# Reordered top-k entry and attention exits in a five-stage transformer kernel

**Profile.** One profiled execution on the slowest core, in us unless ns is written; L12 is line 12 of the kernel. 1 busy time (PEld: TensorE's weight loads), 2 busy tenths in 40 slices (PEclk: granted clock), 3 DMA queues, 4 the chain that ended last, 5 costly groups with the idle time before them and its releaser, 6 DMA issues. The chain is left out here.

```text
span 2175.6 us, 22777 instructions
## 1 busy us (share of the span) xinstructions
PE 1652.4 (76%) x7564; PEld 1194.2 (55%) x7564; DVE 1563.7 (72%) x2676; ACT 1177.7 (54%) x2058; POOL 494.1 (23%) x366
## 2 busy tenths in 40 slices
PE   5579887964969977874787988797487897887078
PEld 2368655633647755641555865564255685665054
DVE  5379776787478977768557978677846896766864
ACT  3147464474736636546563746455654573744646
POOL 5220101511540000421172010060144100033107
PEclk9779898787888989877886999887797898987578
DMA  7330200020041200003015020001103202001000
GB/s 292 97 97 11 88 1 6 20 97 30 5 108 53 80 15 1 5 20 116 10 37 122 12 91 1 5 20 58 68 0 88 75 11 87 1 1 58 0 11 6
DMA packets 33851, 103.60 MB, mean 48 GB/s; under 512 B 9115, under 2 KB 17629, under 8 KB 30254
## 3 DMA queue, kind: packets, MB, share of 16 engines
q1 hardware_dynamic: 32672, 99.07, 14.8%
q10 hardware_dynamic: 1053, 3.01, 0.4%
HBM read 67.27 MB, written 9.31 MB: 35 GB/s over the span
## 5 line engine op out<-in xcount | busy, mean ns | idle before, releaser
L836 DVE TENSOR_TENSOR probsT<-ring,probsT 128x512 fp32r<-128x512 f32 (+3 forms) x512 | 322.8, 637 | 119.5 <-ACT probsT L830 118.2
L830 ACT ACTIVATE probsT<-ring 128x512 fp32r<-128x512 f32 (+3 forms) x512 | 284.8, 558 | 212.9 <-PE ring L805 211.4
L805 PE MATMUL ring<-columns_sb,probs 128*128 128x128 f32 x1856 | 313.8, 286 | 62.0 <-ACT probs L1507 31.9
L950 POOL TENSOR_TENSOR probsT<-probs,probsT 128x512 fp32r<-128x512 f32 x224 | 291.3, 1300 | 184.8 <-ACT probsT L1340 168.1
L805 PEld LDWEIGHTS ring<-columns_sb,probs 128*128 128x128 f32 x1856 | 232.1, 145 | 144.7 <-DVE probsT L836 46.3
L1353 ACT ACTIVATE probs<-scores,nmax 128x1024 f32<-128x1024 f32 (+7 forms) x256 | 236.7, 925 | 81.5 <-DVE nmax L1588 81.5
L1588 DVE TENSOR_REDUCE nmax<-scores 128x1 f32<-128x1024 f32 (+7 forms) x256 | 252.3, 987 | 19.2 <-PE scores L1170 13.4
L505 POOL TENSOR_TENSOR st<-st,exponents 128x8 f32<-128x8 f32 (+2 forms) x36 | 53.9, 1501 | 818.1 <-DVE st L1868 378.2
L818 PE MATMUL context<-probsT,v_pad 128*128 128x512 f32 x448 | 200.6, 448 | 0.0
L1340 ACT ACTIVATE probsT<-probs 128x512 fp32r<-128x512 f32 x224 | 141.5, 632 | 88.1 <-PE context L1217 51.0
L821 PE MATMUL context<-probsT,v_pad 128*128 128x512 f32 x448 | 171.5, 384 | 3.1 <-DVE probsT L836 3.1
(11 more groups left out here) (400 smaller groups left out, 3652.0 us busy)
## 6 DMA issues: line engine op xcount, KB each, us to landing
region<-kept_m_hi SPq DMA_DIRECT2D x4, 2304.0 KB, 11.8
region<-kept_e_hi SPq DMA_DIRECT2D x4, 2048.0 KB, 9.3
region<-kept_m_lo SPq DMA_DIRECT2D x4, 1536.0 KB, 6.6
a_gate<-in_gateT SPq DMA_DIRECT2D x12, 512.0 KB, 3.5
halves<-in_gateT SPq DMA_DIRECT2D x12, 512.0 KB, 4.4
q_late<-q SPq DMA_DIRECT2D x16, 256.0 KB, 4.1
region<-kept_e_lo SPq DMA_DIRECT2D x4, 1024.0 KB, 4.8
region<-region SPq DMA_DIRECT2D x12, 256.0 KB, 4.5
```

The costliest lines, as they stand in the source:

```text
L805: ins = nc.tensor.transpose(R[k % 2][:, chunk(a)], probs[:, x % 2, a, chunk(j)], ident[:])
L830: nc.scalar.activation(probsT[:, 0, m % SPLIT, w:HALF], R[k % 2][:, w:HALF], ACT.Copy)\
L836: nc.vector.tensor_tensor(probsT[:, 1, m % SPLIT, w:HALF], R[k % 2][:, w:HALF], f(probsT[:, 0, m % SPLIT, w:HALF]), ALU.subtract).then_inc ...
L950: nc.gpsimd.tensor_tensor(probsT[:, 1, n % SPLIT, :], hidden[:, n % 3, :], f(probsT[:, 0, n % SPLIT, :]), ALU.subtract)\
```

**Starting point.**

| what | before |
|---|---|
| median of 3 runs | 2178.32 us (2176.24 to 2183.63) |
| profiled execution, its own time | 2177.43 us |
| span of its trace | 2175.6 us |
| TensorE products busy | 1652.4 us (76%) |
| VectorE busy | 1563.7 us (72%) |
| ScalarE busy | 1177.7 us (54%) |
| GpSimd busy | 494.1 us (23%) |
| mean granted TensorE clock | 0.841 of full speed |

**Task.**

```python
def reference(x, ...):
    h = tok(x)                                   # A: (gamma * (q k^T)) v, output projection, prelu
    h = h + rel_attention(layernorm(h))          # B: 4 heads of 16, relative positions, softmax over 1024 keys
    h = h + causal_swiglu_moe(layernorm(h))      # C: causal attention with rope, x = x + y @ wo.T
                                                 # M: rmsnorm, router, 2 of 8 SwiGLU experts
    h = h + cosine_topk_attention(layernorm(h))  # D: unit vectors, cos_sim, top 64 of 1024, softmax, value mix
    h = h + gelu_moe(layernorm(h))               # E: 2 of 8 GELU experts
    return h

# stage D
value = einsum('bnd,ed->bne', x, W) + b
normed_x = x / maximum(norm(x), EPS)
cos_sim = einsum('bnd,bmd->bnm', normed_x, normed_x)
topk_vals, topk_inds = top_k(cos_sim, 64)
attn_sparse = zeros_like(cos_sim).at[..., topk_inds].set(topk_vals)
out = softmax(attn_sparse) @ value
```

**Modification.** In the entry of D, VectorE makes the unit vectors before the normalised x; TensorE transposes them first, into the context banks, and the normalised x second, into the ring banks. Split and stack are made in halves, and scores begin with three of the four pieces. The value projection of D and that of the next sequence's A run behind the eight score rows; the low part of D's values is made while the next power is computed. In the exits of B and C, `exit_sum` of the first half comes one tile earlier, its spread two tiles later, its scaling two tiles later and its projection behind the loop. The weights of the second half are made behind the loop, and its scaling goes inside the first half's normalisation. Filler products are fewer: 4 and 6 become 3 and 3 at B's exit, sixteen become three ahead of C's scores, 4 become 2 at C's exit. Each half of the router's products follows its own transposes.

```diff
                     def tail_b(j):
-                        if j == 3:
+                        if j == 5:
                             exit_spread("B", 0)
-                        elif j == 5:
-                            pe.wait_ge(sem("padded"), 5)
-                            exit_out("B", 0, wout_b[:], D + 1)
 
                     AB.tensor(pe, scores_b, ..., tail=tail_b)
+                    pe.wait_ge(sem("padded"), 5)
+                    exit_out("B", 0, wout_b[:], D + 1)
                     exit_spread("B", 1)
                     exit_out("B", 1, wout_b[:], D + 1)
-                    keep_busy(4)
+                    keep_busy(3)
                     turn_half(0, 1)
-                    keep_busy(6)
+                    keep_busy(3)
                     turn_half(1, 2)
...
                     pe.wait_ge(sem("padded"), 7)
-                    for n in range(12, 16):
-                        pe.wait_ge(sem("C_rope"), n)
-                        keep_busy(4)
+                    pe.wait_ge(sem("C_rope"), 13)
+                    keep_busy(3)
                     pe.wait_ge(sem("C_rope"), 16)
                     def tail_c(j):
-                        if j == 3:
+                        if j == 5:
                             exit_spread("C", 0)
-                        elif j == 5:
-                            exit_out("C", 0, wo_c[:], D)
 
                     AC.tensor(pe, scores_c, ..., tail=tail_c)
+                    exit_out("C", 0, wo_c[:], D)
                     exit_spread("C", 1)
                     exit_out("C", 1, wo_c[:], D)
-                    turn_half(0, 3)
-                    keep_busy(4)
-                    turn_half(1, 4)
+                    keep_busy(2)
                     for j in range(2):
+                        turn_half(j, 3 + j)
                         pe.wait_ge(sem("M_fm"), 2 * j + 1)
                         for c in range(4 * j, 4 * j + 4):
                             ins = mm(R[0][:, c * E:(c + 1) * E], fm[0:D, chunk(c)], router[:], start=True, stop=True)
...
+                    pe.wait_ge(sem("D_unit_x"), 2)
+                    if more:
+                        pe.wait_ge(sem("A_split"), 2)
+                    for c in range(NC):
+                        ins = nc.tensor.transpose(C[c // 4][:, chunk(c % 4)], work[:, chunk(c)], ident[:])
+                        if c % 4 == 3:
+                            ins.then_inc(sem("D_turned_unit"), 1)
                     pe.wait_ge(sem("normalised"), 5)
-                    turn(f_tok, sem("x_turned"))
-                    pe.wait_ge(sem("D_fm"), 1)
-                    by_token(R[0], fm, w_d[:], D + 1, D, sem("D_v"))
-                    pe.wait_ge(sem("D_unit_x"), 2)
                     for c in range(NC):
-                        ins = nc.tensor.transpose(S[0][:, chunk(c)], work[:, chunk(c)], ident[:])
-                    ins.then_inc(sem("D_turned_unit"), 1)
-                    if more:
-                        value_tokens(pe)
-                    pe.wait_ge(sem("D_unit_split"), 2)
-                    pe.wait_ge(sem("D_unit_hi"), 1)
+                        ins = nc.tensor.transpose(R[c // 4][0:D, chunk(c % 4)], f_tok[:, c, :], ident[:])
+                    ins.then_inc(sem("x_turned"), 1)
+                    pe.wait_ge(sem("D_unit_split"), 3)
 
                     def every_row():
+                        pe.wait_ge(sem("D_fm"), 2)
+                        by_token(R[0], fm, w_d[:], D + 1, D, sem("D_v"))
+                        if more:
+                            value_tokens(pe)
                         pe.wait_ge(AD.s("scores_used"), NC)
...
                     def scores_d(n):
+                        if n == 1 and more:
+                            pe.wait_ge(sem("A_split"), 3)
+                        if n == NC // 2:
+                            pe.wait_ge(sem("D_unit_split"), 4)
...
# ScalarE, entry of D
+                    for j in range(2):
+                        act.wait_ge(sem("D_turned_unit"), j + 1)
+                        copy(d_hi[:, half(j)], C[j][:]).then_inc(sem("D_unit_hi"), 1)
                     act.wait_ge(sem("x_turned"), 6)
-                    copy(fm[0:D, :], S[0][0:D, :]).then_inc(sem("D_fm"), 1)
-                    act.wait_ge(sem("D_v"), 1)
-                    copy(v_d[:, :, 0:D], ...).then_inc(sem("D_v_hi"), 1)
-                    act.wait_ge(sem("D_turned_unit"), 1)
-                    copy(d_hi, S[0][:]).then_inc(sem("D_unit_hi"), 1)
-                    if more:
-                        copy_values(act)
+                    for j in range(2):
+                        copy(fm[0:D, half(j)], R[j][0:D, :]).then_inc(sem("D_fm"), 1)
                     for x in range(NC):
                         act.wait_ge(AD.s("scores"), x + 1)
                         fn(probs[:, x // 4, x % 4, :], S[x % 2][:], ACT.Copy, accum_out=sums[:, x:x + 1])
+                    act.wait_ge(sem("D_v"), 1)
+                    copy(v_d[:, :, 0:D], ...).then_inc(sem("D_v_hi"), 1)
+                    if more:
+                        copy_values(act)
...
# VectorE, exits of B (those of C alike)
-                                if j == 2:
+                                if j == 1:
                                     exit_sum("B", 0)
-                                elif j == 4:
-                                    exit_weights("B", 1)
+                                elif j == 6:
                                     exit_scaled("B", 0)
...
                         step(v.tensor_tensor(h[:, part], C[j][:, 0:256]..., f_tok[:, part], ALU.add))
+                        if not j:
+                            exit_scaled("B", 1)
...
+                    exit_weights("B", 1)
+                    exit_sum("B", 1)
                     into_causal(0)
-                    exit_sum("B", 1)
-                    exit_scaled("B", 1)
...
# VectorE, entry of D
-                    scaled(f_tok[:], xc[:], roots[:, 0]).then_inc(sem("normalised"), 1)
                     step(v.tensor_scalar(unit, roots[:, 1], 1e-12, None, ALU.max))
                     step(v.reciprocal(unit, unit))
                     step(v.tensor_tensor(unit, unit, roots[:, 0], ALU.mult))
                     for r in range(2):
                         scaled(twice[:, :, r, :], xc[:], unit).then_inc(sem("D_unit_x"), 1)
+                    scaled(f_tok[:], xc[:], roots[:, 0]).then_inc(sem("normalised"), 1)
                     if more:
                         split_keys(dve, next_tokens)
-                    dve.wait_ge(sem("D_v_hi"), 1)
-                    v.tensor_tensor(v_d[:, :, D:P], ...).then_inc(sem("D_v_lo"), 1)
-                    dve.wait_ge(sem("D_unit_hi"), 1)
-                    v.tensor_tensor(d_lo, S[0][:], f(d_hi), ALU.subtract)...
-                    v.scalar_tensor_tensor(d_stack, f(d_hi), parts[:, 0:1], S[0][:], ALU.mult, ALU.add)...
+                    for j in range(2):
+                        dve.wait_ge(sem("D_unit_hi"), j + 1)
+                        v.tensor_tensor(d_lo[:, half(j)], C[j][:], f(d_hi[:, half(j)]), ALU.subtract)...
+                    for j in range(2):
+                        unit_stack(j)
...
-                    power(v.tensor_scalar(bases[:, 0], above, 1e-12, None, ALU.max))
+                    power(v.tensor_scalar(bases[:, 0], above, 1e-12, None, ALU.max), values_split)
```

More of the change, by code:

```diff
@@ L1468, in _ @@
                         round_tokens(act, next_tokens)
+                    for j in range(2):
+                        act.wait_ge(sem("D_turned_unit"), j + 1)
+                        copy(d_hi[:, half(j)], C[j][:]).then_inc(sem("D_unit_hi"), 1)
                     act.wait_ge(sem("x_turned"), 6)
-                    copy(fm[0:D, :], S[0][0:D, :]).then_inc(sem("D_fm"), 1)
-                    act.wait_ge(sem("D_v"), 1)
-                    copy(v_d[:, :, 0:D], R[0][:].rearrange("p (c d) -> p c d", d=D)).then_inc(sem("D_v_hi"), 1)
-                    act.wait_ge(sem("D_turned_unit"), 1)
-                    copy(d_hi, S[0][:]).then_inc(sem("D_unit_hi"), 1)
-                    if more:
-                        copy_values(act)
+                    for j in range(2):
+                        copy(fm[0:D, half(j)], R[j][0:D, :]).then_inc(sem("D_fm"), 1)
                     for x in range(NC):
@@ L1482, in _ @@
                             .then_inc(AD.s("scores_used"), 1)
+                    act.wait_ge(sem("D_v"), 1)
+                    copy(v_d[:, :, 0:D], R[0][:].rearrange("p (c d) -> p c d", d=D)).then_inc(sem("D_v_hi"), 1)
+                    if more:
+                        copy_values(act)
                     for k in range(COUNTS):
@@ L1853, in _ @@
                             if x == AC.groups - 1:
-                                if j == 2:
+                                if j == 1:
                                     exit_sum("C", 0)
-                                elif j == 4:
-                                    exit_weights("C", 1)
+                                elif j == 6:
```

(26 more changed lines are left out.)

**Outcome.** The kernel now needs 2.9% less time.

The changed kernel took 2117.81 us, median of 4 runs (2114.58 to 2118.36), against 2178.93 us before (4 runs, 2176.24 to 2183.63). The ratio is 0.9714 with a 95% interval of 0.9695 to 0.9734, so 61 us are gone. By the medians that is at the very edge of the range given (2117 to 2163), and by the ratio, 0.9714 of 2178.3, it is 2116 and just outside; the gain is 22 us more than the 39 forecast. The span of the trace is 2116.6 us. The busy time of VectorE is the same (1563.5 us after, 1563.7 before), so for VectorE the time came out of waits. That of TensorE is 37 us less, with 76 products fewer, as many as there are fewer fillers.

The account below looks back on a forecast made before the run. Where the change acts no engine is full; chain latency sets the end, four times over. Savings of 18 (D's entry), 18 (exits), 7 (C's start) and 4 (router) make 47 us, less 8 leaves 39: 2139 us, range 2117 to 2163.

Parts of the forecast that it names:

- the first score would start 6.4 us sooner: D's entry: unit vectors first, projections later; about 6.3 us to the first score instead of 12.7, in each sequence.
- the score rows: D's entry: earlier score rows run longer at the low clock, cutting 6.4 us saved to net 4.5 a sequence, 18 in all.
- a discount without a row: Whole kernel: 8 us taken off the summed 47 us for the clock and for queues not followed.
- The exits: Ends of attention in B and C: stalls go as steps leave the loop; 2.3 us for each exit, 18 in all.
- C's exit with the router: C's attention exit, 2.3 us a sequence, plus half the router's products moved into a wait, 1 us, 4 in all.
- The start of the causal scores: Ahead of C's scores: VectorE idles 2.51 us during sixteen fillers; three remain, saving 1.7 us, 7 in all.
- The danger that was named: Causal tiles and experts' loop: fewer fillers, late clock rise, about 12 us more a sequence, 2188 us; chance of slower 0.04.

**Why the forecast was right in direction and too small.**

**The main cause.** The kernel went from 2178.9 to 2117.8 us because work that the next step did not need was taken out of short chains in which engines wait for one another. Half of it is the entry of the top-k stage. With the new entry alone the kernel took 2145.5 us, 31.6 less than before. With the new exits, fillers and router order alone it took 2145.6, 31.5 less. The parts add up to the whole within 2 us.

**Within the entry, the new order needs the deferral.** The forecast said that the first score would start 6.4 us sooner in each sequence, since TensorE transposes the unit vectors first and the value projections run behind the scores. It was 6.68 us in each: from the last VectorE step before the power to the first score 15.89 us before, 9.21 after. With the value projections put back ahead of the scores and the unit vectors still first, the kernel took 2145.7 us, no better than with the old entry. With the old order and the projections behind the scores it took 2130.1, with both 2117.8. The reason is in the rows: with the projections ahead, TensorE started the first score 7.0 us after VectorE had finished the whole stacked operand, since two projections of 16 products each, in 3.67 and 3.62 us, stood between. The program issues them ahead of the score, so the earlier operand was worth nothing. In the new order the two layouts also got PSUM banks of their own and the split is made in halves; which of the three gives the last 12 us was not measured.

**The step that failed: the score rows.** The forecast took off 1.9 us a sequence, 7.6 in all, because score rows that start sooner would run longer at 1.2 GHz. They ran faster: from the first score to the sums of all eight rows took 49.0 us in the four sequences instead of 53.3. The granted clock over the rows rose from 0.84 to 0.90 of full speed, by sequence, to 0.96 to 1.00. Before, the clock went up 2.7 to 4.2 us after the first score, so about two rows ran at 0.43 us a product instead of 0.23; after, it went up between 0.1 us before and 1.1 us after the first score. The forecast had in effect kept the clock's rise at its old distance from the power step. It moved: the low stretch there was 27.3 us long before and 17.1 after (second sequence), and 17.1 in all four sequences with the new entry alone. With the projections put back ahead, it ended 3.8 to 4.3 us after the first score again and the rows took 13.4 us; with the old order and only the projections deferred, 4.9 to 5.3 us after and 13.8 us. Only both together brought the early rise, and with it the shorter rows. That term was mis-sized by 12 us, which is over half of the 22 us missed. The Trainium skill, in "TensorE: Matmul & The Clock Gate", section "What's actually happening", says that the throttled state is the default and that activity releases it. By that rule the traces agree in that TensorE had been at work ahead of each rise. How much it had worked does not order them: of the low stretch ahead of the first score (second sequence) it was busy 20.2 of 23.4 us before and 12.5 of 16.0 after, and after the change the rise came sooner. Why the two parts together made it rise sooner stays open.

**The second failing step: a discount without a row.** Another 8 us were taken off "for the clock and for queues" that had not been followed. No row stood behind it. The traces show a loss of about 2 us: from the eight row sums to the last hidden tile of the last stage the four sequences took 614.3 us against 613.3, and all that lies outside of the entry, the exits and C's start took 2.1 us more in sum. So this term was too large by 6 us. With the 12 us of the score rows and 2 us by which the other terms together were too small, it takes the 39 us of the forecast to the 59.0 us between the two traces. The medians differ by 61 us; the 2 us more lie in which executions were profiled.

**The exits.** Forecast 9.2 us for each of B's and C's exits; measured 10.8 for B's. C's exit with the router was forecast at 9.2 and 4, together 13, and gave 11.5: it took 24.2 us in two sequences, at a granted clock of 0.71, and 22.5 in the other two, at 0.81. The two misses nearly cancel, which is luck. The mechanism was right: the idle of 1.68 us before the first output projection is gone, and from the last exponential of B to its last product with the values it takes 10.8 us instead of 14.4 to 15.6. Part is paid back, since the first half's projection now stands behind the loop. No run separates the order of the steps from the fewer fillers in the exits, nor from the router's order.

**The start of the causal scores.** Forecast 7 us from having three filler products in place of sixteen ahead of C's scores, measured 7.8 between the same events. In the kernel before the sixteen took 6.1 to 6.5 us in three sequences, mostly at the low clock, and 4.03 in one, at the high clock, and C's first row maximum came 2.6 us late only in the three. But the cost does not belong to the number alone. With only the sixteen put back in the changed kernel they delayed C by 2.1 us in sum, and the time was 2115.6 us, not longer. With the 4 and 6 fillers of B's exit put back too, and the 4 of C's exit, they met the low clock again, C began 2.62 us later each time, and the median rose to 2125.7 us, with runs from 2112.6 to 2134.9; whether that is a loss is open. This was so from the first sequence on, where the two kernels differ ahead of C only in the fillers of B's exit. So in the profiled executions, one of each kernel, most of that cost went with the fewer fillers in B's exit, and not with the reordered exit, which both of these kernels have.

**The danger that was named.** The way to 2188 us was that with fewer fillers the clock would rise late, into the causal tiles and the experts' loop. Its first half came: over C's attention TensorE was at the low level for 10 to 14 us a sequence instead of 7 to 10, and the granted clock there fell from 0.91 to 0.94 down to 0.88 to 0.92. It cost next to nothing, 231.6 us against 231.1 in sum, where 12 us a sequence had been feared. The experts' loop ran at 0.96 to 0.99 of full clock, against 0.92 to 0.99 before, so the second half did not come.

**What to carry to other kernels.**

In a chain of short steps, first ask of every instruction that stands ahead of the next result in its engine's program whether that result needs it: here bringing an operand forward was worth nothing (2145.7 against 2145.6 us) until the work between it and its user was gone. Do not price a stretch with the clock that it had in the old schedule; give the level as a case of its own, in both directions. A discount needs a row behind it like any other term, and filler products should be measured one site at a time, since here their cost depended on the clock that the code in front of them left.

**What the hardware showed that was not expected.**

Sixteen products with 128-column weights and 64 output columns took 3.67 us at 1.2 GHz and 1.90 us at 2.4 GHz. Start to start, one weight load with its product took 213 ns at the low level and 111 ns at the high one, so the time of such a stream halves with the clock as well. The Trainium skill, in "TensorE: Matmul & The Clock Gate", section "LDWEIGHTS (loading the stationary operand)", gives columns / 1.2 ns for a load, whatever the rows. An estimate from that figure for 128 columns is 107 ns. The traces agree at the high level, with 111 ns from load to load; at the low one they show 213 ns, twice the estimate, and there the measurement decides.

The low stretch around D's entry changed its length from 27.3 us (in three of the four sequences) to 17.1 us (in all four) by a change of order and deferral alone, with the same number of TensorE products. In one and the same kernel a filler burst of sixteen took 4.03 us in two sequences and 5.55 in the other two.
